# Expert products as three f32r products of split operands, with the hidden split on GpSimd

**Profile.** The page is one execution under the profiler, slowest core; times in us unless marked ns, Lnnn a source line. Parts: engine busy times, 40 slices in busy tenths (PEclk is TensorE's granted clock), DMA queues, the critical chain, the costliest instruction groups (busy, mean ns, idle before and its releaser), DMA issues. The chain is left out here.

```text
span 2298.4 us, 29243 instructions
## 1 busy us (share of the span) xinstructions
PE 1851.9 (81%) x10402; PEld 1237.6 (54%) x10402; DVE 1267.1 (55%) x2136; ACT 971.3 (42%) x2058; POOL 502.5 (22%) x475
## 2 busy tenths in 40 slices
PE   6837999999999148558747999999999467999990
PEld 3414555565554137435524555555554266888880
DVE  3547777766763485534465776766674253222225
ACT  2312766766667034333303666656566211111111
POOL 2330001001010167523310211313123202222220
PEclk9856999999999668888957999999999757999995
DMA  5886332332410423456793443433340235555544
GB/s 178 252 200 120 75 66 55 86 85 54 104 31 20 135 73 110 129 176 212 231 187 79 86 84 70 104 78 84 84 88 20 69 104 177 195 195 192 192 149 151
DMA packets 159363, 274.74 MB, mean 120 GB/s; under 512 B 18896, under 2 KB 97008, under 8 KB 159248
## 3 DMA queue, kind: packets, MB, share of 16 engines
q1 hardware_dynamic: 143328, 234.29, 38.0%
q0 software_dynamic: 10208, 30.94, 4.1%
q10 hardware_dynamic: 5712, 8.00, 1.7%
HBM read 180.62 MB, written 89.93 MB: 118 GB/s over the span
## 5 line engine op out<-in xcount | busy, mean ns | idle before, releaser
L779 ACT ACTIVATE at_probs<-at_bank 128x512 f32<-128x512 f32 (+3 forms) x1536 | 694.9, 493 | 473.6 <-PE at_bank L935 453.5
L824 DVE TENSOR_REDUCE at_mx<-at_bank 128x2 f32<-128x1024 f32 (+3 forms) x640 | 695.5, 1115 | 244.9 <-PE at_bank L895 152.4
L935 PE MATMUL at_bank<-at_qst,at_kst 128*128 128x512 f32 (+3 forms) x1536 | 528.0, 392 | 39.5 <-DMA at_qst<-at_sh 26.1
L895 PE MATMUL at_bank<-at_kst,at_qst 126*128 126x512 f32 (+3 forms) x1536 | 422.6, 374 | 89.3 <-DMA at_qst<-at_page 35.0
L935 PEld LDWEIGHTS at_bank<-at_qst,at_kst 128*128 128x128 f32 x1536 | 271.3, 190 | 316.2 <-ACT at_probs L779 254.0
L895 PEld LDWEIGHTS at_bank<-at_kst,at_qst 126*128 126x128 f32 x1536 | 265.7, 201 | 152.8 <-issue 66.3
L950 PE MATMUL at_bank<-at_probs,at_vaug 128*32 128x512 f32 (+3 forms) x3072 | 328.8, 500 | 0.7
L732 POOL TENSOR_SCALAR at_xr<-at_xr,at_mv,at_rstd 128x256 f32<-128x256 f32 x64 | 77.1, 1217 | 590.0 <-DVE at_rstd L812 590.0
L746 POOL TENSOR_SCALAR_AFFINE_SELECT at_probs<-at_probs 128x512 f32<-128x512 f32 x128 | 81.2, 634 | 499.8 <-ACT at_probs L779 499.8
L1760 PE MATMUL moe_bank<-moe_xsT,moe_w 128*128 128x256 f32 x736 | 164.8, 383 | 1.2 <-DVE moe_xsT L1670 1.2
L1542 ACT ACTIVATE moe_hid<-moe_bank,moe_small 128x256 f32<-128x256 f32 x92 | 38.5, 470 | 299.4 <-PE moe_bank L1760 299.4
(11 more groups left out here) (200 smaller groups left out, 1868.0 us busy)
## 6 DMA issues: line engine op xcount, KB each, us to landing
moe_w<-e_w1T SPq DMA_DIRECT2D x23, 1024.0 KB, 5.0
moe_w<-e_w2T SPq DMA_DIRECT2D x23, 1024.0 KB, 5.6
qk_parts<-pj_nat SPq DMA_DIRECT2D x64, 256.0 KB
v_parts<-pj_values SPq DMA_DIRECT2D x8, 2048.0 KB, 8.9
at_qst<-qk_parts SPq DMA_DIRECT2D x64, 256.0 KB
at_kst<-qk_parts SPq DMA_DIRECT2D x64, 256.0 KB
qk_parts<-pj_nat SPq DMA_DIRECT2D x32, 512.0 KB, 5.6
at_vaug<-v_parts SPq DMA_DIRECT2D x26, 512.0 KB, 6.5
```

Of the source, the lines that this page charges most:

```text
L779: nc.scalar.activation(probs[:, s % 3, j, off:], bank[:, e % 3, off:], ACT.Exp, scale=SCALE).then_inc(s_ex, 1)
L824: nc.vector.tensor_reduce(out=into, in_=src[:, :, 0:nj * w].rearrange("p b (n w) -> p b n w", n=nj), axis=AX.X, op=ALU.max).then_inc(s_rd, 1)
L895: ins = nc.tensor.matmul(dst[:, par, a * w:a * w + w], qst[G % NBUF][0:RMAX, j, qt * P:(qt + 1) * P], kst[G % NBUF][0:RMAX, j, c * BLK:c * ...
L935: nc.tensor.matmul(bank[:, e % 3, off:], kst[G % NBUF][:, j, kt * P:(kt + 1) * P], qst[G % NBUF][:, j, qb * BLK + off:(qb + 1) * BLK], sta ...
```

**Timings so far.**

- median of three runs: 2295.39 us (2295.26 to 2300.92)
- profiled execution: 2299.98 us, span 2298.4 us
- PE busy: 1851.9 us (81%)
- DVE, ACT, POOL busy: 1267.1 us (55%), 971.3 us (42%), 502.5 us (22%)
- L1760, first product, PE: 736 instructions, 164.8 us
- L1771, second product, PE: 736 instructions, 162.7 us
- L1752, transposes of a slot, PE: 4 in 0.60 us
- L1542, relu, ACT: 92 of 128x256, mean 470 ns
- L1678, relu, DVE: 92 of 128x256, mean 479 ns
- L1157, f32 to f32r copy of 128x512 in the mixture stage, ACT: mean 628 ns
- L1227, f32r subtraction of 128x512 in the mixture stage, DVE: mean 683 ns

**Computes.**

```python
aff = x @ centroids.T
assign = jnp.argmax(aff, axis=1)
...
for e in range(nE):
    h = _layernorm(xs, ln_g[e], ln_b[e])
    h = jax.nn.relu(h @ w1[e].T + b1[e])      # 256 -> 1024
    ye = xs + h @ w2[e].T + b2[e]             # 1024 -> 256
    y = y + jnp.where((es == e)[:, None], ye, 0.0)
out_sorted = alpha * y + (1.0 - alpha) * xs
```

**Patch.** Each f32 operand of the two expert products is split into a high part, its f32r copy, and a low part, the operand minus that copy; a product becomes three f32r products (high by high, high by low, low by high). ScalarE makes all high parts, VectorE the low parts of both weights and of the slot's features, GpSimd the low parts of the hidden values in four pairs of 128x512, between the fetches and the scatters of the slot. The split weights and the hidden values have one buffer each; `xsTp` has two. The count of bias adds starts at one. The second product runs over the hidden blocks on the outside and the two token tiles on the inside, in one bank for each token tile. The one-hot tables lose one of three parts (the lane numbers now start at one, and a place is free where the sum is zero) and lie in buffers that are free at that time.

```diff
 PARTS = ((0, 0), (0, 1), (1, 0))
-        xsT = [S.sb(f"xsT{i}", [P, DC, TS]) for i in range(2)]
-        hid = [S.sb(f"hid{i}", [P, FC, TS]) for i in range(2)]
+        xsT = S.sb("xsT", [P, DC, TS]); xsTp = [S.sb(f"xsTp{i}", [P, 2, DC, TS], F32R) for i in range(2)]
+        hid = S.sb("hid", [P, FC, TS]); hidp = S.sb("hidp", [P, 2, FC, TS], F32R)
+        w1p = S.sb("w1p", [P, 2, DC, FF], F32R); w2p = S.sb("w2p", [P, 2, FC, D], F32R)
...
 sync
+                    hold(sp, s_w1l, j + 1, s_passed)
                     load_first(e, i)
-                hold(sp, s_ys, j + 1, s_passed)
+                hold(sp, s_ys, j + 2, s_passed)
+                    hold(sp, s_w2l, j + 1, s_passed)
                     load_second(e, i)
...
 gpsimd
+            pool.sem_inc(s_hl, NPAIR)
...
             for j in range(NSLOT):
                 if j:
                     pool.wait_ge(s_yd[(j - 1) % 2], 16 * SUB * ((j - 1) // 2 + 1))
                     pool.sem_inc(s_free, 1)
                 if j + 2 < NSLOT:
                     pool.wait_ge(s_t, j + 1)
                     load_slots(j + 2)
-                pool.wait_ge(s_ys, j + 1)
+                for n in range(NPAIR):
+                    f = slice(2 * n, 2 * n + 2)
+                    pool.wait_ge(s_hh, NPAIR * j + n + 1)
+                    nc.gpsimd.tensor_tensor(out=hidp[:, 1, f, :], in0=hid[:, f, :], in1=hidp[:, 0, f, :].bitcast(F32), op=ALU.subtract).then_inc(s_hl, 1)
+                pool.wait_ge(s_ys, j + 2)
                 for n in range(SUB):
                     nc.gpsimd.indirect_dma_start(out=result_d[:, :], ...
...
 scalar
+            def high_first(j, turn, i):
+                act.wait_ge(s_w1[i], 16 * turn + 16)
+                nc.scalar.copy(w1p[:, 0, :, :], w1[i][:, :, :]).then_inc(s_w1h, 1)
+            def high_second(j, turn, i, first=False):
+                act.wait_ge(s_w2[i], 32 * turn + 32)
+                if first is False:
+                    act.wait_ge(s_o, SUB * j)
+                nc.scalar.copy(w2p[:, 0, :, :], w2[i][:, :, :]).then_inc(s_w2h, 1)
+            def high_hidden(j, n):
+                act.wait_ge(s_ra if n < 2 else s_rv, 4 * j + 2 * (n % 2) + 2)
+                nc.scalar.copy(hidp[:, 0, 2 * n:2 * n + 2, :], hid[:, 2 * n:2 * n + 2, :]).then_inc(s_hh, 1)
             def tile(j, turn, i, following, second):
                 act.wait_ge(s_sm[i], 16 * turn + 16)
+                act.wait_ge(s_hl, NPAIR * j + NPAIR)
                 for f in range(FC // 2):
...
+                    if f == 2:
+                        high_hidden(j, 0)
+                high_hidden(j, 1)
+                high_hidden(j, 2)
+                high_hidden(j, 3)
+                if following:
+                    high_first(j + 1, turn + i, 1 - i)
+                    act.wait_ge(s_xg, j + 2)
+                    nc.scalar.copy(xsTp[1 - i][:, 0, :, :], xsT[:, :, :]).then_inc(s_xh, 1)
+                    high_second(j + 1, turn + i, 1 - i)
...
 vector
+            def low_first(j, i):
+                dve.wait_ge(s_w1h, j + 1)
+                nc.vector.tensor_tensor(out=w1p[:, 1, :, :], in0=w1[i][:, :, :], in1=w1p[:, 0, :, :].bitcast(F32), op=ALU.subtract).then_inc(s_w1l, 1)
+                dve.wait_ge(s_xh, j + 1)
+                nc.vector.tensor_tensor(out=xsTp[i][:, 1, :, :], in0=xsT[:, :, :], in1=xsTp[i][:, 0, :, :].bitcast(F32), op=ALU.subtract).then_inc(s_xl, 1)
+            def low_second(j, i):
+                dve.wait_ge(s_w2h, j + 1)
+                nc.vector.tensor_tensor(out=w2p[:, 1, :, :], in0=w2[i][:, :, :], in1=w2p[:, 0, :, :].bitcast(F32), op=ALU.subtract).then_inc(s_w2l, 1)
             def tile(j, turn, i, following, second):
+                dve.wait_ge(s_hl, NPAIR * j + NPAIR)
...
                 if following:
                     gain_shift(j + 1, turn + i, 1 - i)
+                    low_first(j + 1, 1 - i)
...
                 for n in range(SUB):
+                    dve.wait_ge(s_o, SUB * j + n + 1)
+                    ins = nc.vector.tensor_tensor(out=ys[i][:, n, :], in0=bank[:, 6 + n, 0:D], in1=b2[i][:, :], op=ALU.add)
                 ins.then_inc(s_ys, 1)
+                if following:
+                    low_second(j + 1, 1 - i)
...
 tensor
-                                               start=(kc == 0), stop=(kc == DC - 1))
+                        for pw, px in PARTS:
+                            ins = nc.tensor.matmul(hidden_bank(f), w1p[:, pw, kc, f * P:(f + 1) * P], xsTp[i][:, px, kc, :], ...
                 if following:
                     transpose_slots(j + 1, turn + i, 1 - i)
-                pe.wait_ge(s_w2[i], 32 * turn + 32)
+                pe.wait_ge(s_w2l, j + 1)
+                pe.wait_ge(s_ys, j + 1)
+                for f in range(FC):
+                    if f % 2 == 0:
+                        pe.wait_ge(s_hl, NPAIR * j + NPAIR + f // 2 + 1)
+                    for n in range(SUB):
+                        for px, pw in PARTS:
+                            ins = nc.tensor.matmul(bank[:, 6 + n, 0:D], hidp[:, px, f, n * P:(n + 1) * P], w2p[:, pw, f, :], ...
+                        if f == FC - 1:
+                            ins.then_inc(s_o, 1)
```

More of the change, by code:

```diff
@@ L1375, in experts @@
         xT = [S.sb(f"xT{i}", [P, DC, T]) for i in range(2)]
+        NPAIR = FC // 2
         bounds = S.sb("bounds", [P, NSUB + 1]); lanes = S.sb("lanes", [P, P]); lane = S.sb("lane", [P, 1]); spare = S.sb("spare", [P, NSUB]); tile_no = S.sb("tile_no", [P, NTILE])
-        places = S.sb("places", [P, 3, NTILE, NSUB], BF16)
         high_part = S.sb("high_part", [P, NTILE]); low_part = S.sb("low_part", [P, NTILE])
@@ L1393, in experts @@
         xs = [S.sb(f"xs{i}", [P, SUB, D]) for i in range(2)]
-        xsT = [S.sb(f"xsT{i}", [P, DC, TS]) for i in range(2)]
-        hid = [S.sb(f"hid{i}", [P, FC, TS]) for i in range(2)]
+        xsT = S.sb("xsT", [P, DC, TS]); xsTp = [S.sb(f"xsTp{i}", [P, 2, DC, TS], F32R) for i in range(2)]
+        hid = S.sb("hid", [P, FC, TS]); hidp = S.sb("hidp", [P, 2, FC, TS], F32R)
+        w1p = S.sb("w1p", [P, 2, DC, FF], F32R); w2p = S.sb("w2p", [P, 2, FC, D], F32R)
         ys = [S.sb(f"ys{i}", [P, SUB, D]) for i in range(2)]
         bank = S.ps("bank", [P, 8, BLK])
+        in_half = xT[1][:, 1, :].bitcast(BF16)[:, 0:NTILE * NSUB].rearrange("p (t s) -> p t s", s=NSUB)
+        places = hid[:, :, :].rearrange("p f t -> p (f t)").bitcast(BF16)[:, 0:2 * NTILE * NSUB].rearrange("p (k t s) -> p k t s", k=2, s=NSUB)
         NC = 12
@@ L1411, in experts @@
         s_t = S.sem("slots_transposed"); s_xg = S.sem("slot_features_ready")
+        s_w1h = S.sem("first_weights_high"); s_w1l = S.sem("first_weights_split"); s_w2h = S.sem("second_weights_high"); s_w2l = S.sem("second_weights_split")
+        s_xh = S.sem("slot_features_high"); s_xl = S.sem("slot_features_split"); s_hh = S.sem("hidden_high"); s_hl = S.sem("hidden_split")
         s_h = S.sem("hidden_ready"); s_ra = S.sem("relu_by_act"); s_rv = S.sem("relu_by_dve")
@@ L1494, in _ @@
         def _(pool):
+            pool.sem_inc(s_hl, NPAIR)
             pool.wait_ge(s_place, 1)
-            nc.gpsimd.tensor_tensor(out=places[:, 1, :, :], in0=places[:, 0, :, :], in1=tile_no[:, :].unsqueeze(2).broadcast_to([P, NTILE, NSUB]),
+            nc.gpsimd.tensor_tensor(out=places[:, 0, :, :], in0=in_half[:, :, :], in1=tile_no[:, :].unsqueeze(2).broadcast_to([P, NTILE, NSUB]),
                                     op=ALU.mult).then_inc(s_wide, 1)
@@ L1534, in _ @@
             act.wait_ge(s_place, 1)
-            nc.scalar.activation(places[:, 2, :, :], places[:, 0, :, :], ACT.Identity, scale=lane[:, 0:1]).then_inc(s_lanes, 1)
+            nc.scalar.activation(places[:, 1, :, :], in_half[:, :, :], ACT.Identity, scale=lane[:, 0:1]).then_inc(s_lanes, 1)
+            def high_first(j, turn, i):
[9 more added lines that the diff above has]
+                nc.scalar.copy(hidp[:, 0, 2 * n:2 * n + 2, :], hid[:, 2 * n:2 * n + 2, :]).then_inc(s_hh, 1)
             def tile(j, turn, i, following, second):
                 act.wait_ge(s_sm[i], 16 * turn + 16)
+                act.wait_ge(s_hl, NPAIR * j + NPAIR)
                 for f in range(FC // 2):
@@ L1541, in tile @@
                         act.wait_ge(s_h, 4 * j + f // 2 + 1)
-                    nc.scalar.activation(hid[i][:, f, :], hidden_bank(f), ACT.Relu, bias=small[i][:, f:f + 1]).then_inc(s_ra, 1)
+                    nc.scalar.activation(hid[:, f, :], hidden_bank(f), ACT.Relu, bias=small[i][:, f:f + 1]).then_inc(s_ra, 1)
+                    if f == 2:
[8 more added lines that the diff above has]
+                    high_second(j + 1, turn + i, 1 - i)
+            high_first(0, 0, 0)
+            act.wait_ge(s_xg, 1)
+            nc.scalar.copy(xsTp[0][:, 0, :, :], xsT[:, :, :]).then_inc(s_xh, 1)
+            high_second(0, 0, 0, True)
             slot_tiles(act, tile)
@@ L1641, in _ @@
             steps.settled()
```

(46 more changed lines are left out.)

**After the run.** Run time went up by 6.7%.

| | before | after |
|---|---|---|
| median of four runs | 2297.22 us (2295.26 to 2300.92) | 2449.18 us (2447.65 to 2455.46) |
| ratio | | 1.0665, 95% interval 1.064 to 1.0689 |
| span of the profiled execution | 2298.4 us | 2453.8 us |
| first to last bias add (22 slots) | 1933.32 to 2246.46, 313.1 us | 1935.62 to 2401.81, 466.2 us |

The kernel is 152 us slower, about twice the forecast 76 us. The slots alone are 153.1 us longer; all that comes before and behind them together grew by 2.3 us.

What follows compares the result with a forecast made beforehand. The prediction took a GpSimd chain of scatter landing, fetches and hidden subtractions to bound each slot at 17.5 us, 3.3 us more: 73 us over 22 slots, plus about 3 us ahead, 2295.4 + 76 = 2371 us, range 2335 to 2402 us.

Steps and rivals of the forecast that it cites:

- That TensorE's work shrinks: Experts stage, per slot: 96 f32r instructions at 0.124 us plus 0.6 us of transposes, 12.5 us, 1.7 us less than before.
- The copies and subtractions on the other engines: Experts stage: ScalarE and VectorE each get about 6 us more per slot, below 10 us with their present work.
- the ring: Experts stage: GpSimd's hidden subtractions sit between scatter wait, two fetches and next scatter; 17.5 us per slot, 3.3 us more.
- Bias add to first fetch: Each slot, end of bias add to first fetch: 7.6 us, of which 5.03 us is the scatter's landing.
- The two fetches: GpSimd's two fetches in each slot: 2.3 us, followed by 0.3 us of issue.
- a way to a longer ring: Experts stage: VectorE's large subtractions and GpSimd's could hinder each other and lengthen the slot; no size given.
- The subtractions and what follows them: After the fetches: four GpSimd hidden subtractions, 5.3 us with handovers, then twelve TensorE matmuls, 1.5 us.
- Half a bias add: End of each slot: VectorE has half a bias add left after the last matmuls, 0.5 us.
- What comes ahead of the slots: Before the first product: splitting the first slot's weights and features adds about 3 us.
- The way to the other side: Experts stage: scatter lands within about 1 us, slot takes 12.5 us, kernel 2256 us; chance of faster 4%.

**Why the prediction was wrong in size and right in direction.**

**The cause of the outcome.** GpSimd makes the low parts of the hidden values between the wait for the last slot's scatter and the next scatter, and the second product needs them. So scatter, landing, two fetches, first subtraction, second product and bias add follow one another in every slot: 21.05 us in the slot looked at (21.19 in the mean of 22), against the 14.22 us that TensorE's f32 products had set. With the subtractions moved ahead of the wait and nothing else changed, the kernel took 2287.67 us instead of 2449.18, and 0.9949 of the kernel before it (interval 0.9928 to 0.997). The order costs 161.5 us, more than the whole loss of 152 us. About 41 us of it are the lower clock under the second product, told below.

**That TensorE's work shrinks.** The forecast had 0.124 us for an f32r matmul instruction of 256 columns. Right: the first product took 5.92 us for 48, 0.123 us each, against 7.07 us for the 32 instructions of the f32 form. TensorE's clock was no part of that sum, and in the second product this failed, below.

**The copies and subtractions on the other engines.** The forecast gave ScalarE and VectorE about 6 us of them each per slot. ScalarE has 6656 columns of copies, which at the forecast's own pace is 8.2 us; measured were 6.9 us, and 8.8 us with its relu. That misreading changed nothing, as ScalarE is not on the ring.

**That the ring through GpSimd decides.** Right, and the forecast direction came from it. Its sum was 17.5 us and 21.05 us were measured. Of the 3.55 us between them, 1.4 us are a fetch issue that was held up, 1.4 us the lower clock, 0.5 us the wrong overlap of subtractions and product, and 0.25 us the way to the first fetch:

- Bias add to first fetch: forecast 7.6 us, measured 7.85 us (2132.16 to 2140.01). Right in sum. The parts are others: the second scatter's issue took 3.07 us instead of 0.99, and the wait behind it 3.19 us instead of 5.03.
- The two fetches: forecast 2.6 us with their gaps, measured 4.0 us (2140.01 to 2144.01). Mis-sized by 1.4 us. VectorE's 2.29 us subtraction of the first weights' low parts began at 2140.86 and held the second fetch to 2.70 us; with that subtraction cut short it took 0.97 us. The forecast named this as a way to a longer ring but gave it no price. The Trainium skill, "GPSIMD Engine Reference", section "Key points", says that GpSimd shares its SBUF interfaces with VectorE and is in contention with VectorE instructions that have two SBUF inputs; this case's trace agrees, 2.70 us beside such an instruction and 0.97 us without.
- The subtractions and what follows them: the forecast put four subtractions (5.3 us) and twelve matmuls (1.5 us) in a row, 6.8 us. This step failed. Measured were 8.75 us (2144.01 to 2152.76): one subtraction, 1.28 us, and then the whole second product, 7.43 us. Even at full clock the product takes 5.99 us and is slower than the three subtractions left, 3.7 us, so it and not GpSimd sets the end of this stretch. With all four subtractions shrunk from 4.96 to 0.75 us the kernel became only 24 us faster, where four on the ring would have given about 93 (22 times 4.21). By itself this mistake is small: 1.28 and 5.99 us are 0.5 us more than 6.8. The rest of the 1.95 us is the clock, 7.43 us instead of 5.99.
- The clock, left out of the forecast. The ring leaves TensorE without a matmul for 7.4 us in nearly every slot; the granted clock falls in that time and the second product starts near 0.5 of full speed, 1.2 GHz. The 23 second products took 179.2 us; with the subtractions moved ahead, no idle time over 1 us before them and the clock at 1.00, they took 138.2 us. That is 41 us, more than half of the 76 us by which the forecast fell short and the largest single term that it lacked.
- Half a bias add: forecast 0.5 us, measured 0.46 us. Right.

**What comes ahead of the slots.** The forecast put 3 us on the split of the first slot's weights and features. Right, as far as two profiles can show it: the first bias add came 2.3 us later, and TensorE waited 4.06 us for the first features instead of 1.17.

**The way to the other side.** It supposed that the landing of the scatter falls to about 1 us, as the weight loads no longer start beside it, and that the slot then takes 12.5 us. Its own terms do not reach that: 17.5 us with 4.0 us less of landing is 13.5 us. The loads still started beside it, and even with the large loads left out the fetch came 5.3 us after the second issue (2136.62 to 2141.95) instead of 6.3 us. The other side was reached in an experiment by another way, by order: the landing was not shortened but passed under other work.

**The range.** 2335 to 2402 us did not hold 2449. Its upper end allowed 1.4 us per slot for what the ring had beyond the sum; the fetch alone took that, and the second product with its clock 2 us more.

**What to carry to other kernels.**

When work is handed to an engine that runs in program order, look at what it waits for just before: here a landing that had cost nothing while GpSimd had no other duty became part of every slot. Close the ring on paper with every engine in it, and at each hand-over of pieces ask which side is slower, the one that makes them or the one that uses them. The slower side is on the ring whole. Of the faster one only one piece is: the first where it makes the pieces, the last where it uses them. Where a new wait would leave TensorE idle as long as here (7.4 us), reckon with a lower clock for the product behind it: here it took 7.41 to 8.65 us instead of 5.99.

**What the runs showed of the hardware.**

- The issue of the second scatter was held from about 1.0 to 3.07 us by VectorE's subtraction for the second weights, at no cost: with that subtraction cut short, the next fetch still came 6.31 us after the start of that issue, against 6.26 us. In these two runs the landing counts from the start of the issue, however long the issue took. With the large weight loads left out it was 5.33 us.
- The hold between GpSimd and VectorE works both ways. VectorE's subtraction of 128x2048 took 2.29 us when it was running before GpSimd issued its second fetch, which waited for it. With the hidden subtractions moved ahead it began under GpSimd's last two and took 3.66 us. With the large weight loads left out it began 0.5 us before GpSimd's four, under a fetch issue that was already running, and took 7.61 us; the four took 4.98 us beside it, against 4.96 us in the changed kernel.
- The length of the idle time does not by itself decide how slow the product behind it is. In the changed kernel the product took 7.41, 8.65 and 7.87 us in turn, each behind 7.44 us of idle time. It took 8.60 us behind 5.76 us with the weights' subtractions cut short, 7.88 us behind 6.41 us with the hidden subtractions cut short, and 7.3 and 8.3 us in turn behind 4.8 us with the large loads left out. The product before the idle time was the same, 5.92 us, in all of them. What decides when the clock returns was not isolated.
